# Low parts of the normed rows made ahead, and moved keys and queries, in a two-layer attention kernel

## The edit

For the first six blocks of layer 0 the low part of `x1` is now made when the block's rows are normed: ScalarE copies the high part into `ebuf` (step 12 after the block), VectorE subtracts (step 13), SyncE stores the result as `lo_kept` (step 14), and the next block's edge rows are loaded into the same buffer at step 15 rather than 12. In layer 1 the pairs 128 to 139 load rows and low parts; only the four from `LATE` on are subtracted, on VectorE. The last key rows are transposed at `STEPS + 6` ahead of the product, the queries of block 10 move from step 138 to 136, the first out products from 141 and 142 to 142 and 143, and the last block's ahead-weighing from 125 and 126 to 124 and 127. The shift steps are written differently and come out at the same places.

```diff
+LO_BLOCKS = (LATE - STEPS) // 2
@@ shift_steps
-    for b in range(2 * BLOCKS):
+    for b in (*range(BLOCKS), *range(BLOCKS + 1, 2 * BLOCKS)):
...
+    for n in range(PAIRS):
+        steps[STEPS - 2 + n] = (STEPS + n,)
@@ keys_at, queries_at, outs_at
-    return {STEPS - 17: (1, 5), STEPS - 3: (1, 6), STEPS + 5: (1, 7)}.get(step)
+    return {STEPS - 17: (1, 5), STEPS - 3: (1, 6), STEPS + 6: (1, 7)}.get(step)
...
-    if step == STEPS - 10:
-        return BLOCKS + 1
-    return b if b and b != BLOCKS + 1 else None
+    if step in (STEPS - 10, STEPS + 8):
+        return BLOCKS + 1 + (step > STEPS)
+    return b if b and b not in (BLOCKS + 1, BLOCKS + 2) else None
...
-        if s is not None and EARLY <= s < PARTS - 1:
+        if s is not None and EARLY < s < PARTS - 1:
             return s, 2 * k
+        if step == LATE + 2 + k:
+            return EARLY, 2 * k
@@ SyncE
-                    sp.dma_start(f32(ring_rows(g))[:, :, 1, 0:D - 1], src).then_inc(in_v[k], 16)
+                    part = 0 if g < LATE else 1
+                    sp.dma_start(f32(ring_rows(g))[:, :, part, 0:D - 1], src).then_inc(in_v[k], 16)
+                    if g < LATE:
+                        sp.wait_ge(out_lo, 16 * (i // 2 + 1))
+                        src = lo_kept[i // 2].rearrange("p (t d) -> p t d", t=QT)[:, i % 2 * 2:i % 2 * 2 + 2, 0:D - 1]
+                        sp.dma_start(f32(ring_rows(g))[:, :, 1, 0:D - 1], src).then_inc(in_lo[k], 16)
...
-                sp.wait_ge(rows_lo, i + 1)
+                if g < LATE:
+                    sp.wait_ge(rows_hi, i + 1)
+                    sp.wait_ge(in_lo[k], 16 * ((g - STEPS) // RING + 1))
+                else:
+                    sp.wait_ge(rows_lo, g - LATE + 1)
+                if g < STEPS + RING:
+                    sp.wait_ge(ring_columns, 2 * i + 2)
...
+            def store_lo(b):
+                sp.wait_ge(x1_lo, b + 1)
+                sp.dma_start(lo_kept[b], ebuf[:]).then_inc(out_lo, 16)
...
+                b = block_at(t, PAIRS + 14)
+                if b is not None and b < LO_BLOCKS:
+                    store_lo(b)
+                b = block_at(t, PAIRS - 1)
+                if b is not None and 1 <= b < BLOCKS - 1:
+                    load_epilogue(b)
                 b = BLOCKS - 1 if t == STEPS - 8 else block_at(t, PAIRS - 4)
-                if b is not None and t != STEPS - 4:
+                if b is not None and t != STEPS - 4 and (b == 0 or b >= BLOCKS - 1):
                     load_epilogue(b)
@@ GpSimd
-            def split_low(g):
-                pool.wait_ge(rows_hi, g - STEPS + 1)
-                rows = ring_rows(g)
-                nc.gpsimd.tensor_tensor(rows[:, :, 1, 0:D - 1], f32(rows)[:, :, 1, 0:D - 1], f32(rows)[:, :, 0, 0:D - 1], ALU.subtract
-                                        ).then_inc(rows_lo, 1)
...
-                if STEPS <= t + 2 < STEPS + PAIRS:
-                    split_low(t + 2)
@@ TensorE
-                if g < STEPS + PAIRS:
-                    pe.wait_ge(rows_lo, g - STEPS + 1)
+                if g < LATE:
+                    pe.wait_ge(rows_hi, g - STEPS + 1)
+                    pe.wait_ge(in_lo[g % RING], 16 * ((g - STEPS) // RING + 1))
...
+                elif g < STEPS + PAIRS:
+                    pe.wait_ge(rows_lo, g - LATE + 1)
...
+                    if t == STEPS + 6:
+                        key_products(1, BLOCKS - 1)
                     turned_product(t)
...
-                if keys_at(t):
+                if keys_at(t) and t < STEPS:
                     key_products(*keys_at(t))
@@ ScalarE
-                copy(rows[:, :, 0, 0:D - 1], f32(rows)[:, :, 1, 0:D - 1]).then_inc(rows_hi, 1)
+                copy(rows[:, :, 0, 0:D - 1], f32(rows)[:, :, 0 if g < LATE else 1, 0:D - 1]).then_inc(rows_hi, 1)
+
+            def x1_high(b):
+
+                act.wait_ge(normed, b + 1)
+                act.wait_ge(out_e, 16 * min(b + 4, BLOCKS))
+                copy(rows_of(ebuf).bitcast(F32R), accs[:, :, 0:D]).then_inc(x1_hi, 1)
...
+                b = block_at(t, PAIRS + 12)
+                if b is not None and b < LO_BLOCKS:
+                    x1_high(b)
+                if STEPS <= t + 2 < STEPS + PAIRS:
+                    split_high(t + 2)
                 if t == STEPS + 4:
                     norm(BLOCKS - 1)
...
-                if STEPS <= t + 2 < STEPS + PAIRS:
-                    split_high(t + 2)
@@ VectorE
+            def x1_low(b):
+                dve.wait_ge(x1_hi, b + 1)
+                nc.vector.tensor_tensor(rows_of(ebuf), accs[:, :, 0:D], rows_of(ebuf), ALU.subtract).then_inc(x1_lo, 1)
+
+            def split_low(g):
+                dve.wait_ge(rows_hi, g - STEPS + 1)
+                rows = ring_rows(g)
+                low(rows[:, :, 1, 0:D - 1], f32(rows)[:, :, 1, 0:D - 1], rows[:, :, 0, 0:D - 1]).then_inc(rows_lo, 1)
...
+                if LATE <= t + 1 < STEPS + PAIRS:
+                    split_low(t + 1)
...
-                if t in (STEPS - 3, STEPS - 2):
-                    weigh_ahead(BLOCKS - 1, t - (STEPS - 3))
+                if t in (STEPS - 4, STEPS - 1):
+                    weigh_ahead(BLOCKS - 1, t // (STEPS - 1))
...
+                b = block_at(t, PAIRS + 13)
+                if b is not None and b < LO_BLOCKS:
+                    x1_low(b)
```

More of the change, by code:

```diff
@@ L341, in adj_resnorm @@
         v_kept = nc.dram_tensor("v_kept", (PAIRS, P, 2 * ROW), F32).ap()
+        lo_kept = nc.dram_tensor("lo_kept", (BLOCKS, P, QT * D), F32).ap()
         rows_kept = nc.dram_tensor("rows_kept", (PAIRS, P, 4 * D), F32).ap()
@@ L363, in adj_resnorm @@
         out_v = [sem(f"out_v{k}") for k in range(RING)]
+        in_lo = [sem(f"in_lo{k}") for k in range(RING)]
+        out_lo = sem("out_lo")
         out_split = [sem(f"out_split{k}") for k in range(RING)]
@@ L375, in adj_resnorm @@
         wv_less = sem("wv_less")
+        x1_hi = sem("x1_hi")
+        x1_lo = sem("x1_lo")
         rows_hi = sem("rows_hi")
@@ L567, in load_epilogue @@
                     wait_past(sp, res_used, b)
+                    wait_past(sp, out_lo, 16 * min(b, LO_BLOCKS))
                     sp.dma_start(ebuf[:], e_kept[b]).then_inc(in_edge, 16)
@@ L1126, in acc_rows @@
                 wait_past(act, out_rows, 16 * b)
+                if 1 <= b <= LO_BLOCKS:
+                    act.wait_ge(x1_lo, b)
                 if b >= BLOCKS - 2:
```

## The computation

```python
# layer 0
lQ, lK, lV = masked_x @ Wlq, x @ Wlk, x @ Wlv + blv
local_scores = where(adj, lQ @ lK.T * scale, -1e9)
max_score = maximum(max(local_scores, axis=1), maximum(global_scores, es))
le, ge, ee = exp(local_scores - max_score), exp(global_scores - max_score), exp(es - max_score)
denom = sum(le, -1) + ge + ee
res = le / denom @ lV + ge / denom * gV + ee / denom * eV
x1 = layernorm(x + maximum(res, masked_x))
# layer 1
scores = where(adj.T, (x1 @ Wq.T) @ (x1 @ Wk.T).T, -1e30)
attn = where(adj.T, softmax(scores, axis=1), 0)
out = layernorm(x1 + attn @ (x1 @ Wv.T))
```

## The kernel as it stood

| | |
|---|---|
| time, median of 3 | 1648.6 us (1645.31 to 1648.96) |
| profiled execution, its own time | 1651.23 us |
| profiled execution, span | 1648.6 us |
| mean granted TensorE clock | 0.996 |
| TensorE busy | 1616.9 us (98%) |
| TensorE idle from 900 to 1060 us of the span | 13.2 us |
| VectorE busy | 1245.6 us (76%) |
| ScalarE busy | 894.3 us (54%) |
| GpSimd busy | 709.8 us (43%) |
| DMA | 227.60 MB, mean 138 GB/s |

### Its profile

The page is one execution under the profiler, slowest core; times in us unless marked ns, Lnnn a source line. Parts: engine busy times, 40 slices in busy tenths (PEclk is TensorE's granted clock), DMA queues, the critical chain, the costliest instruction groups (busy, mean ns, idle before and its releaser), DMA issues.

```text
span 1648.6 us, 23016 instructions
## 1 busy us (share of the span) xinstructions
PE 1616.9 (98%) x8884; PEld 1389.9 (84%) x8884; DVE 1245.6 (76%) x1673; ACT 894.3 (54%) x992; POOL 709.8 (43%) x341
## 2 busy tenths in 40 slices
PE   8999999999999999999999889999999999999997
PEld 7889999998999989988889678788888888888876
DVE  6776687787878778797787987868677676867873
ACT  4335555655555565555645565555555555555654
POOL 5004344344444434434343754434444443444566
PEclk9999999999999999999999999999999999999999
DMA  9445444555444555544443444343434334343344
GB/s 264 140 144 147 134 129 135 140 148 149 141 122 135 154 139 147 160 144 142 142 144 125 147 147 147 108 130 108 136 114 126 123 111 129 106 139 111 122 153 141
DMA packets 181899, 227.60 MB, mean 138 GB/s; under 512 B 75040, under 2 KB 142496, under 8 KB 181792
## 3 DMA queue, kind: packets, MB, share of 16 engines
q1 hardware_dynamic: 181792, 226.15, 45.4%
HBM read 178.90 MB, written 30.44 MB: 127 GB/s over the span
## 4 chain that ended last, share of the span: by engine, by line
PE 90%; DVE 5%; issue 2%; ACT 1%; DMA 1%; POOL 0%; POOLq 0%; DVEq 0%; ACTq 0%
PE ps_s L761 47%; PE ps_acc L933 20%; PE ps_acc L909 7%; PE ps_acc L911 7%; PE ps_acc L910 7%; DVE run L1295 1%; PE ps_s L786 1%; DVE slots L1279 1%; DMA adj<-in_adj_dram 1%; DVE slots L1331 1%; PE ps_s L892 0%; PE ps_s L898 0%; DMA vring<-rows_kept 0%; DVE keys_lo L1224 0%; DVE accs L1408 0%
## 5 line engine op out<-in xcount | busy, mean ns | idle before, releaser
L684 POOL TENSOR_TENSOR probs_lo<-slots,probs_hi 128x1024 fp32r<-128x1024 f32 x256 | 633.7, 2477 | 904.3 <-ACT probs_hi L1045 904.1
L761 PE MATMUL ps_s<-q_split,keys_hi 128*128 128x512 f32 x2048 | 647.2, 397 | 10.2 <-DVE q_split L1224 3.4
L1117 ACT ACTIVATE slots<-slots 128x1024 f32<-128x1024 f32 x256 | 271.6, 1061 | 587.4 <-DVE slots L1331 587.3
L1279 DVE TENSOR_TENSOR slots<-ps_s,mask 128x512 f32<-128x512 f32 x512 | 347.2, 687 | 215.8 <-PE ps_s L761 212.4
L761 PEld LDWEIGHTS ps_s<-q_split,keys_hi 128*128 128x128 f32 x2048 | 373.1, 189 | 92.3 <-DVE q_split L1224 10.3
L761 PE MATMUL ps_s<-q_split,keys_lo 128*128 128x512 f32 x1024 | 404.7, 395 | 0.0
L933 PE MATMUL ps_acc<-probs_hi,vring 128*128 128x512 f32 x1024 | 322.0, 396 | 5.0 <-POOL vring L690 3.8
L1331 DVE TENSOR_TENSOR slots<-slots,ps_s 128x1024 f32<-128x1024 f32 x256 | 309.2, 1211 | 8.2 <-PE ps_s L898 7.5
L1295 DVE TENSOR_TENSOR run<-run,slots 128x1024 f32<-128x1024 f32 x220 | 308.1, 1400 | 0.8
L909 PE MATMUL ps_acc<-vring,probs_hi 128*128 128x258 f32 x1024 | 291.0, 284 | 0.6 <-ACT accs L1045 0.6
L911 PE MATMUL ps_acc<-vring,probs_lo 128*128 128x258 f32 x1024 | 290.0, 283 | 0.0
(11 more groups left out here) (148 smaller groups left out, 896.2 us busy)
## 6 DMA issues: line engine op xcount, KB each, us to landing
vring<-v_kept SPq DMA_DIRECT2D x128, 514.0 KB, 3.4
vring<-rows_kept SPq DMA_DIRECT2D x112, 512.0 KB, 3.4
adj<-in_adj_dram SPq DMA_DIRECT2D x64, 256.0 KB, 3.8
v_kept<-vring SPq DMA_DIRECT2D x16, 514.0 KB, 3.7
rows_max<-in_L_gnn_masked_x_dram SPq DMA_DIRECT2D x16, 512.0 KB, 6.0
rows_kept<-vring SPq DMA_DIRECT2D x16, 512.0 KB, 3.7
xslab<-in_x_dram SPq DMA_DIRECT2D x8, 512.0 KB, 8.1
e_kept<-ebuf SPq DMA_DIRECT2D x8, 512.0 KB, 3.8
```

The costliest lines, as they stand in the source:

```text
L684: nc.gpsimd.tensor_tensor(probs_lo[:, SLOT[g]], pair_slot(g), f32(probs_hi[:, g % RING]), ALU.subtract).then_inc(p_lo, 1)
L761: last = nc.tensor.matmul(dst, lhs(i, h), rhs(j, h), start=n == 0, stop=n == len(terms) - 1)
L1117: nc.scalar.activation(pair_slot(g), pair_slot(g), ACT.Exp).then_inc(exped, 1)
L1279: nc.vector.tensor_tensor(slots[:, SLOT[g], par * QB:(par + 1) * QB], bank(n), mask[:, place % 2, par], ALU.add).then_inc(bank_done, 1)
```

## Measured

The edit saved 0.5% of the run time.

The changed kernel takes 1640.19 us (median of 5 runs, 1638.41 to 1641.49) against 1648.6 us before (median of 5, 1645.31 to 1649.31). The ratio is 0.995, with a 95% interval of 0.9936 to 0.9965: faster by 8 us. The spans of the two profiled executions differ a little more, 1648.6 to 1639.3 us.

The account below looks back on a forecast made before the run. TensorE sets the time, busy for 1616.9 of 1648.6 us. Gains of 3.8, 3.1, 2.0 and 1.0 us less 2.5 taken back sum to -7.4 us: 1641 us, 1635 to 1649 in 8 of 10 cases.

Parts of the forecast that it names:

- the nearest rival: Change of layers: TensorE's direct wait for the rows' low parts, 3.8 us, is what costs; no chance given.
- the time to be won lay in the change of layers: From 900 to 1060 us, where the first layer gives way to the second, TensorE stands idle for 13.2 us.
- layer 0 would mostly hide the added copies, subtractions and stores: Layer 0: six ScalarE copies, six VectorE subtractions of 1.2 to 2.4 us and the stores lie before VectorE's crowded stretches.
- the way to a slower kernel that it feared most: Layer 0: each added subtraction delays mask additions, 2 us to TensorE, 12 in all; about 1657 us; slower 0.10.
- the 2.5 us that the prediction gave back: Later keys, queries nearer the dense stretch and added VectorE and DMA work take back an estimated 2.5 us.
- the 3.1 us put on the earlier third queries: Change of layers: asking for the third queries two steps earlier can remove TensorE's 3.1 us wait on q_split.
- the 3.8 us of waiting for the subtractions: Change of layers: TensorE's 3.8 us wait for GpSimd's subtractions themselves can vanish.
- the 2.7 us of waiting for the norm: Last rows' norm: its inverse root stands behind a GpSimd subtraction; about 2 of TensorE's 2.7 us wait can vanish.
- The clock: Change of layers: the granted clock, 0.88 in one slice with a long gap, returns and may give 1 us.
- the sum of -7.4 us: Whole kernel: -(3.8 + 3.1 + 2.0 + 1.0) + 2.5 = -7.4 us.
- the 1.53 us multiply-adds: Change of layers: 128x256 VectorE multiply-adds on L1472 take 1.53 us beside GpSimd's subtractions, and 0.48 us on L1453.

## Afterwards

### Why the prediction was right, and where its steps were not

The forecast was 1641 us (1635 to 1649), faster; measured were 1640.19 us, with a ratio to the kernel before of 0.995 (0.9936 to 0.9965).

**Main cause.** The gain comes from taking twelve subtractions of the normed rows off GpSimd in the stretch where the first layer gives way to the second. With the premade low parts alone the kernel took 1641.1 us, where the kernel before took 1649.27 on the same chip: the whole gain. With the moved keys, queries and out products alone it took 1648.76 us: no change. With the twelve subtractions simply left out it took 1639.58 us (ratio to the kernel before 0.9939), and with a subtraction that nobody reads put back in their place 1649.6 us, against 1647.01 of the kernel before measured with it (ratio 1.0011, 1.0 to 1.0021). That last run also settles the nearest rival: TensorE had no low part to wait for, and still the whole gain was gone. What costs is that GpSimd is busy with them, not TensorE's direct wait for the result. The unread subtraction held GpSimd for 26.0 us, somewhat longer than the 21.7 us of the twelve that it stands for, so a small part of its loss can be its own.

**How it reaches TensorE.** VectorE is full there, busy for 39.9 of the 40 us from 900 to 940: it closes the last rows of layer 0 (divide, join, add, norm) beside masks and maxima. An operation of it with two SBUF inputs waits until a GpSimd subtraction that began before it is over, and the reverse: before the change the four 128x256 multiply-adds that divide the last rows took 5.91 us beside three GpSimd operations, after it 1.66 us with GpSimd idle for most of them. Counted in the timelines from 895 to 985 us as length beyond that of the same operation beside an idle GpSimd, VectorE lost about 20.8 us before and 14.7 after, 21.1 with the moved places alone, 10.7 with the low parts alone, 11.0 with the subtractions left out and 18.4 with the unread one. Only 5.8 of the 20.8 us were spent behind the subtractions of the rows themselves; the rest was behind the low parts of the probabilities, which stand between them on GpSimd. The norm also needs an inverse root on GpSimd, which stood behind a subtraction. From the copy of the last accumulated rows to that root it was 943.48 - 909.99 = 33.5 us before, 938.44 - 908.43 = 30.0 after, 33.4 with the unread subtraction and 28.0 with none. TensorE's idle time between 900 and 1060 us fell from 13.2 to 5.7 us.

**Right: where the time was.** The prediction held that the time to be won lay in the change of layers, that layer 0 would mostly hide the added copies, subtractions and stores, and that the gain would be some 7 us. TensorE was busy for 399.03 and 399.02 us of the 400 from 500 to 900 us before and after, and the six added VectorE subtractions took 1.21 us each. So the way to a slower kernel that it feared most, 2 us of each block passed on to TensorE, didn't come about. The price of the added work, by the run that has neither it nor the subtractions, is 1.5 us, with intervals that overlap, so the 2.5 us that the prediction gave back are neither confirmed nor excluded.

**Wrong: the 3.1 us put on the earlier third queries.** The prediction said that asking for the third queries two steps earlier would remove TensorE's 3.1 us wait on q_split. The wait did fall, to 0.4 us, but mostly not for that reason: with the low parts alone and the queries at their old step it was 0.7 us, and with only the queries put back into the full change it was 0.8 us, and the kernel took 1639.31 us, no slower than the full change. What the trace of before shows ahead of the gap is VectorE held up by GpSimd in the chain of the late maximum: a 128x512 copy took 2.59 us behind a 2.40 us GpSimd operation, and a difference of 128x4 elements 1.23 us behind one of the subtractions. Counted as above, the four operations of that chain (running maximum, join with the earlier maximum, copy, difference) lost 5.7 us to GpSimd before, 4.2 with the unread subtraction, 3.3 with the moved places alone, 2.8 with the low parts alone and 2.2 in the full change; TensorE's wait was 3.1, 2.2, 1.4, 0.7 and 0.4 us. The copy alone stayed slow in the full change (2.63 us), behind a low part of the probabilities. That the wait follows from this loss is read from how the two go together, and was not tested by itself.

**Wrong as a term by itself: the 3.8 us of waiting for the subtractions.** The prediction counted TensorE's direct wait for them as 3.8 us to be won. The wait vanished, but the unread subtraction shows that taking this wait away wins nothing while GpSimd stays as busy. With the low parts alone 2.0 us of it still stood there, as a wait for the copy of the accumulated rows (0.5 us in the full change).

**Sized a little off.** Of the 2.7 us of waiting for the norm the prediction took 2.0 off. The wait for the norm is gone, but 1.3 us of waiting for mask additions stand in its place, and 0.9 us for the low part of the keys that now come a step later. The clock gave 2.0 us of TensorE's busy time, not 1.0: the granted clock of the stretch went from 0.98 to 1.00, and the slices at 0.83 and 0.88, in part at the lower level of 1.2 GHz behind TensorE's two longest gaps, are gone. That return isn't sure: with the low parts alone, at the same idle time, the profiled execution had 1617.1 us of busy time, no less than before. Together 7.3 us of idle time and 2.0 us of slower matmuls make the 9.3 us between the two profiled executions. So it is in part luck that the sum of -7.4 us came within 1 us of the measured 8.4: two of its terms, the 3.8 and the 3.1 us, stand for one cause that it named and gave no term of its own, GpSimd's holding up of VectorE.

**Blurred: which VectorE work would speed up.** The prediction took the 1.53 us multiply-adds as the mark of the subtractions. They did fall to 0.47 us, but another four went from 0.48 to 1.56 us, as they now stand beside the low parts of the probabilities on GpSimd, and a 128x1024 addition that stood beside them already kept its 3.5 us. The removed operations shorten the total of such meetings; which instruction pays is a matter of phase.

**Open.** With two powers of 128x4 in the place of each subtraction the kernel took 1642.07 us, against 1649.6 with the unread subtraction, though GpSimd was held for 34.4 and not 26.0 us, and no VectorE operation waited for a power. So queue time alone isn't the cost: by the ratios to the kernel before it makes up about half of it (0.9977 against 0.9939 without and 1.0011 with the subtraction). How exact that half is isn't settled, as the kernel without subtractions was measured with other runs of the kernel before. What the moved places add to the low parts isn't told from nothing either: 1641.1 us without them, 1640.19 with them.

### What to carry to other kernels

Where VectorE is full and GpSimd works in SBUF beside it, count the meetings as well as the queues: each GpSimd subtraction of whole rows can add up to its whole length to one VectorE operation with two SBUF inputs, and it also shifts every later GpSimd operation into other meetings. Making such a by-product earlier, in a stage where VectorE has slack, can be nearly free: here, with 6 MB more of DMA traffic, its price of 1.5 us isn't told from nothing. And a wait that TensorE shows on one semaphore in a crowded stretch can be the end of a backlog: put the cost on what filled the backlog, and test the named wait by moving it alone before a term of the sum is given to it.

### What the runs showed of the hardware

- A 128x4 shift on VectorE, 0.15 us where GpSimd is idle, takes 2.31 to 2.37 us right behind the start of a 2.4 us GpSimd subtraction; a tiny operation waits as long as a large one.
- The blocking goes both ways: the subtraction of the probabilities on GpSimd, 2.44 us elsewhere, took 3.48 us beside a VectorE operation of two SBUF inputs that had started first.
- A power of two 128x4 operands on GpSimd takes 1.01 us alone and 1.43 us on average in this stretch, an addition of the same size 0.2 us. Beside a VectorE operation of two SBUF inputs that began first a power takes 1.9 to 2.1 us, and ends about 0.87 us behind it; but no VectorE operation waited for a power, and two 128x1024 additions took their usual 1.21 us each inside pairs of them.
- The clock alone can part two executions: the low parts alone had 5.8 us of TensorE's idle time between 900 and 1060 us and the kernel without subtractions 6.0, and their profiled spans differ by 4.4 us, nearly all of it TensorE busy time (1617.1 and 1613.0 us). The first had two slices of ten us at a granted clock of 0.83 there, each with a gap of TensorE in it (9.09 and 8.13 us busy), and the second none below 1.00.
